# Rows for three sparse products kept in device memory as three two-byte parts, and gathered in that form

## The edit

The rows `u` in device memory become 3 x 256 two-byte values (top part, middle part, last part) in place of 256 four-byte ones. They are split in the turn that finishes the tile, by ScalarE and VectorE. The start of a product loads the parts of the 21 dense tiles in three transfers and computes none. A chunk is gathered as 1536 bytes a row, and is multiplied in three two-byte matmuls with a two-byte one-hot. The gathered rows sit in a ring of three half windows (15 chunks). In the first turn of a product the dense blocks and the chunks now run ahead of what is fed to TensorE. `sixes` writes out six turns in the loop body for the ring's numbers.

```diff
-    u_d = [dram(f"u{k}_rows", (NP, C)) for k in range(3)]
+    u_d = [dram(f"u{k}_rows", (NP, 3 * C), BF16) for k in range(3)]
...
+    RING, HW = 3, WIN // 2
...
-        rows = sb("rows", [P, 2, WIN, C])
-        hot = sb("hot", [P, WIN, P])
+        rows = sb("rows", [P, RING * HW, 3, C], BF16)
+        hot = sb("hot", [P, WIN, P], BF16)
...
+                def load_parts(g):
+                    some = slice(g * PG, (g + 1) * PG)
+                    sp.dma_start(parts_[:, some, :, :].rearrange("p t m c -> p t (m c)"),
+                                 u_d[k][g * PG * P:(g + 1) * PG * P].rearrange("(t p) c -> p t c", p=P)).then_inc(S[f"parts{g}"], 16)
...
-                for t in range(NT):
-                    if t >= 2:
-                        pool.wait_ge(S["chunked"], t - 1)
-                    for i in range(WIN):
-                        pool.indirect_dma_start(rows[:, t % 2, i, :], None, u_d[k],
-                                                bass.IndirectOffsetOnAxis(ap=cols[:, t * WIN + i:t * WIN + i + 1], axis=0)
-                                                ).then_inc(S[f"gathered{t % 2}"], 16)
+                for g in range(2 * NT):
+                    if g >= RING:
+                        pool.wait_ge(S["chunked"], g - RING + 1)
+                    for i in range(HW):
+                        c = g * HW + i
+                        pool.indirect_dma_start(wide(rows[:, c % (RING * HW), :, :]), None, u_d[k],
+                                                bass.IndirectOffsetOnAxis(ap=cols[:, c:c + 1], axis=0)
+                                                ).then_inc(S[f"gathered{g % RING}"], 16)
...
-                for j in range(KD):
-                    act.activation(parts_[:, j, 0, :], cur[:, j, :], ACT.Copy, scale=dinv[:, j:j + 1]).then_inc(S["p0"], 1)
-                    if j:
-                        middle(j - 1)
-                middle(KD - 1)
...
-                def next_rows(t, h):
+                def top_part(t, h):
...
-                    act.activation(u_row[:, h, :], tile_of(out, t), ACT.Copy, scale=dinv[:, ds(t, 1)]).then_inc(S["u_made"], 1)
+                    act.activation(u_row[:, h, 0, :], tile_of(out, t), ACT.Copy, scale=dinv[:, ds(t, 1)]).then_inc(S["u_top"], 1)
+
+                def middle_part(t, h):
+
+                    act.wait_ge(S["u_left"], t + 1)
+                    act.copy(u_row[:, h, 1, :], u_rest[:, :]).then_inc(S["u_mid"], 1)
...
+                def rest_part(t, h):
+
+                    dve.wait_ge(S["u_top"], t + 1)
+                    dve.scalar_tensor_tensor(u_rest[:, :], tile_of(out, t), dinv[:, ds(t, 1)], u_row[:, h, 0, :], ALU.mult, ALU.subtract
+                                             ).then_inc(S["u_left"], 1)
+
+                def last_part(t, h):
+
+                    dve.wait_ge(S["u_mid"], t + 1)
+                    dve.sem_inc(S["dve_turn"], 1)
+                    dve.tensor_tensor(u_row[:, h, 2, :], u_rest[:, :], u_row[:, h, 1, :], ALU.subtract).then_inc(S["u_made"], 1)
...
-                def gathered(t, h):
+                def gathered(t, h, uses, ring):
                     pe.wait_ge(S["hot_made"], t + 1)
-                    pe.wait_ge(S[f"gathered{h}"], (t - h) * (8 * WIN) + 16 * WIN)
-                    for i in range(WIN):
-                        ins = pe.matmul(bank[6 + h][:, 0:C], hot[:, i, :], rows[:, h, i, :], start=False, stop=i == WIN - 1)
-                    ins.then_inc(S["chunked"], 1)
+                    for b in range(2):
+                        r = (ring + b) % RING
+                        pe.wait_ge(S[f"gathered{r}"], uses[b] * (16 * HW) + 16 * HW)
+                        for i in range(HW):
+                            for m in range(3):
+                                ins = pe.matmul(bank[6 + h][:, 0:C], hot[:, b * HW + i, :], rows[:, r * HW + i, m, :], start=False,
+                                                stop=b == 1 and i == HW - 1 and m == 2)
+                        ins.then_inc(S["chunked"], 1)
...
-                def fed_dense(t, h, i):
+                def fed_dense(t, h, i, uses, ring):
...
+                    first = isinstance(t, int) and t == 0
+                    if first:
+                        dense(t, h, 0, KD)
+                        gathered(t, h, uses, ring)
+                        pe.wait_ge(S["l3_in"], 64)
+                        if k == 2:
+                            pe.wait_ge(S["w_in"], 64)
                     pe.wait_ge(S["norm"], i + 1)
```

More of the change, by code:

```diff
@@ L804, in phases @@
     turn(HALF, 1, False)
-    with eng.Fori(HALF // 2 + 1, NT // 2 - 1) as it:
+    for t in range(HALF + 1, HALF + 3):
+        turn(t, t % 2, False)
+    with eng.Fori(HALF // 2 + 2, NT // 2 - 1) as it:
         turn(it * 2, 0, False)
@@ L809, in phases, with sixes @@
         turn(t, t % 2, False)
+def sixes(eng, turn):
+    for t in range(6):
+        turn(t, t % 2, t // 2, [(2 * t + b) // 3 for b in range(2)], 2 * t % 3)
+    with eng.Fori(1, NT // 6) as it:
+        for j in range(6):
+            turn(it * 6 + j, j % 2, it * 3 + j // 2, [it * 4 + (2 * j + b) // 3 for b in range(2)], 2 * j % 3)
+    for t in range(NT // 6 * 6, NT):
+        turn(t, t % 2, t // 2, [(2 * t + b) // 3 for b in range(2)], 2 * t % 3)
 def norm_stats(dve, s, stats, mean, var, rstd, ready, rooted):
@@ L947, in turn @@
                     keep_blocks(t, h, (0, 1))
+                    if not first and (not isinstance(t, int) or t >= FIRST_U):
+                        middle(t - FIRST_U, h, 2)
                     act.wait_ge(S["v"], t + 1)
@@ L963, in _ @@
                 phases(act, turn)
+                for i in range(0, len(LEFT), 2):
+                    middle(NT - FIRST_U + i // 2, (i // 2 + 1) % 2, min(2, len(LEFT) - i))
             @block.vector
@@ L996, in edge_hot, with split_u, last_part @@
                                               ).then_inc(S["hot_made"], 1)
-                def scale_u(n, h, b):
-                    dve.wait_ge(S["w3kept"], n + 1)
+                def split_u(t, n, h, w):
+                    dve.wait_ge(S["w3kept"], t + w)
                     dve.sem_inc(S["dsteps2"], 1)
-                    dve.tensor_scalar(u_row[:, h, b, :], flat_b(n), col(dinv, n), None, ALU.mult).then_inc(S["u_made"], 1)
+                    for b in range(w):
+                        ins = dve.tensor_scalar(u_row[:, h, b, 0, :], flat_b(t + b), col(dinv, t + b), None, ALU.mult)
+                    ins.then_inc(S["u_top"], 1)
+                    dve.wait_ge(S["u_top"], n + 1)
+                    dve.sem_inc(S["dsteps2"], 1)
+                    for b in range(w):
+                        ins = dve.scalar_tensor_tensor(u_rest[:, b, :], flat_b(t + b), col(dinv, t + b), u_row[:, h, b, 0, :], ALU.mult, ALU.subtract)
+                    ins.then_inc(S["u_left"], 1)
+                def last_part(n, h, w):
+                    dve.wait_ge(S["u_mid"], n + 1)
+                    dve.sem_inc(S["dsteps2"], 1)
+                    dve.tensor_tensor(u_row[:, h, 0:w, 2, :], u_rest[:, 0:w, :], u_row[:, h, 0:w, 1, :], ALU.subtract).then_inc(S["u_made"], 1)
                 def finish_degrees():
@@ L1034, in turn @@
                     dve.scalar_tensor_tensor(t_k[:, h, :], KG[:, 0:C], 0.0, t_exp[:, :], ALU.max, ALU.add).then_inc(S["kdone"], 1)
+                    scaling = not first and not (isinstance(t, int) and t == HALF)
+                    if scaling:
+                        wait_past(dve, S[f"u_out{h}"], (t - (FIRST_U + h)) * 8)
+                        split_u((t - FIRST_U) * 2, t - FIRST_U, h, 2)
                     if not last(t):
@@ L1040, in turn @@
                             edge_hot(t, b)
-                    elif isinstance(t, int) and t == HALF:
+                    elif scaling:
+                        last_part(t - FIRST_U, h, 2)
+                    else:
                         finish_degrees()
[L1043 to L1047, removed]
                 phases(dve, turn)
-                for i, t in enumerate(LEFT):
-                    h = (i // 2 + 1) % 2
+                for i in range(0, len(LEFT), 2):
+                    h, n, w = (i // 2 + 1) % 2, NT - FIRST_U + i // 2, min(2, len(LEFT) - i)
                     dve.wait_ge(S[f"u_out{h}"], 16 * len(range(FIRST_U + h, NT, 2)))
-                    scale_u(t, h, i % 2)
+                    split_u(LEFT[i], n, h, w)
+                    last_part(n, h, w)
                 dve.wait_ge(S["base"], NT)
@@ L1235, in _, with load_adj, load_term, load_xt @@
                 every = lambda a: a.rearrange("(a n) -> a n", a=1).to_broadcast([P, C])
+                def load_adj(t, h):
+                    sp.dma_start(adj[:, h, :], v["adj_d"][:, ds(t * (KD * P), KD * P)]).then_inc(S[f"adj{h}"], 16)
+                def load_term(t, h):
+                    sp.dma_start(term[:, h, :], rowtile(term_d, t)).then_inc(S[f"term_in{h}"], 16)
+                def load_xt(t, h):
```

(83 more changed lines are left out.)

110 lines of the change are left out of this document (45 added, 65 removed).

## The computation

```python
deg_inv_sqrt = jnp.where(deg > 0, jax.lax.rsqrt(jnp.maximum(deg, 1e-30)), 0.0)
Lvals = -deg_inv_sqrt[row] * deg_inv_sqrt[col]
Lvals = jnp.where(row == col, Lvals + 1.0, Lvals)
def spmm(v):
    return jax.ops.segment_sum(Lvals[:, None] * v[col], row, num_segments=num_nodes)
out = jnp.matmul(x, weight[0])
Tx_1 = spmm(x)
out = out + jnp.matmul(Tx_1, weight[1])
for k in range(2, K + 1):
    Tx_2 = 2.0 * spmm(Tx_1) - Tx_0
    out = out + jnp.matmul(Tx_2, weight[k])
    Tx_0, Tx_1 = (Tx_1, Tx_2)
...
xn = _layernorm(x, axis=-1)
x = x + _L0_gnn_ref(xn, ...) + _L0_mix_ref(xn[None], ...)[0]
x = x + _L0_ffn_ref(_layernorm(x, axis=-1)[None], ...)[0]
```

## The kernel as it stood

| what | value |
|---|---|
| time, median of 3 runs | 3468.36 us (3467.06 to 3470.2) |
| the profiled execution's own time | 3465.7 us |
| its span in the profile | 3464.0 us |
| busy, share of the span: TensorE, its weight loads, GpSimd, VectorE, ScalarE | 89%, 77%, 52%, 48%, 26% |
| first and last dense matmul of the three products | 721.6 us, 2844.7 us |
| product 0: starts of the query product in two turns on end | 1003.72 us, 1017.11 us |
| product 1: starts of the chunk products two turns apart | 1800.08 us, 1827.99 us |
| 700 to 1430 us: GB/s, DMA share, granted TensorE clock | 180, 0.58, 0.96 |
| 1500 to 2200 us: the same | 168, 0.53, 0.97 |
| 2270 to 2960 us: the same | 143, 0.46, 0.96 |

### One profiled run, no edit

The page is one execution under the profiler, slowest core; times in us unless marked ns, Lnnn a source line. Parts: engine busy times, 40 slices in busy tenths (PEclk is TensorE's granted clock), DMA queues, the critical chain, the costliest instruction groups (busy, mean ns, idle before and its releaser), DMA issues. The chain is left out here.

```text
span 3464.0 us, 64791 instructions
## 1 busy us (share of the span) xinstructions
PE 3089.5 (89%) x22229; PEld 2668.6 (77%) x22229; DVE 1662.2 (48%) x3387; ACT 886.1 (26%) x2342; POOL 1805.4 (52%) x1764
## 2 busy tenths in 40 slices
PE   1846999979999999799999995999999995899985
PEld 1734665569999988698888885999999984799974
DVE  7887995554444444322222223444333337345446
ACT  4436557720000001200000002111111116233333
POOL 1001000067777775677777773666666653455550
PEclk9999999989999999899999997999999997999997
DMA  0032334555666564555555553555555532833336
GB/s 12 1 98 96 140 140 188 209 170 186 191 188 190 187 190 145 167 176 175 174 174 182 174 176 115 160 161 160 161 160 161 160 119 75 275 108 108 106 94 224
DMA packets 270545, 526.08 MB, mean 152 GB/s; under 512 B 45786, under 2 KB 173038, under 8 KB 270404
## 3 DMA queue, kind: packets, MB, share of 16 engines
q1 hardware_dynamic: 173524, 288.17, 24.6%
q0 software_dynamic: 81472, 222.21, 20.9%
q10 hardware_dynamic: 15408, 14.03, 1.9%
HBM read 407.87 MB, written 116.37 MB: 151 GB/s over the span
## 5 line engine op out<-in xcount | busy, mean ns | idle before, releaser
L1346 POOL DMA_INDIRECT prod_rows<-u_rows,cols x1470 | 1503.4, 1023 | 1053.5 <-issue 879.5
L1650 PE MATMUL bank<-prod_parts,prod_adj 128*128 128x256 bf16 x9261 | 1063.7, 273 | 4.1 <-DMA prod_adj<-adjacency 4.1
L1650 PEld LDWEIGHTS bank<-prod_parts,prod_adj 128*128 128x128 bf16 x9261 | 908.8, 98 | 118.5 <-DMA prod_adj<-adjacency 4.9
L1659 PE MATMUL bank<-prod_rows,prod_hot 128*128 128x256 f32 x2940 | 658.8, 379 | 0.0
L1659 PEld LDWEIGHTS bank<-prod_rows,prod_hot 128*128 128x128 f32 x2940 | 551.0, 190 | 71.4
L1553 DVE SCALAR_TENSOR_TENSOR rows_a<-bank,back,prod_term 128x256 f32 (+1 forms) x98 | 47.4, 484 | 544.6 <-PE bank L1659 544.6
L1553 DVE SCALAR_TENSOR_TENSOR rows_b<-bank,back,prod_term 128x256 f32 (+1 forms) x49 | 23.7, 484 | 524.3 <-PE bank L1659 524.3
L1459 DVE TENSOR_TENSOR prod_hot<-locs,iota 128x1280 f32<-128x1280 f32 (+1 forms) x147 | 218.2, 1485 | 8.0 <-issue 5.3
L2158 PEld LDWEIGHTS bank<-expert_col,expert_w_tile 128*128 128x128 f32 x1696 | 199.6, 194 | 6.7 <-issue 4.1
L2158 PE MATMUL bank<-expert_col,expert_w_tile 128*128 128x128 f32 x1696 | 200.4, 277 | 2.7 <-DVE expert_w_tile L2112 2.0
L2167 PE MATMUL bank<-expert_w,expert_hid_t 128*128 x848 | 200.8, 380 | 0.0
(11 more groups left out here) (410 smaller groups left out, 3939.8 us busy)
## 6 DMA issues: line engine op xcount, KB each, us to landing
prod_adj<-adjacency SPq DMA_DIRECT2D x147, 672.0 KB, 4.2
adjacency<-first_made SPq DMA_DIRECT2D x49, 672.0 KB, 3.0
prod_rows<-u_rows,cols POOLq DMA_INDIRECT x1470
expert_w<-in_L_ffn_w SPq DMA_DIRECT2D x32, 512.0 KB, 7.3
expert_b<-in_L_ffn_b ACTq DMA_DIRECT2D x106, 128.0 KB, 3.8
term_rows<-first_t_term SPq DMA_DIRECT2D x49, 256.0 KB, 2.0
prod_t_col<-xt_rows SPq DMA_DIRECT2D x98, 128.0 KB
prod_term<-term_rows SPq DMA_DIRECT2D x98, 128.0 KB, 2.3
```

Of the source, the lines that this page charges most:

```text
L1346: pool.indirect_dma_start(rows[:, t % 2, i, :], None, u_d[k], bass.IndirectOffsetOnAxis(ap=cols[:, t * WIN + i:t * WIN + i + 1], axis=0)). ...
L1650: ins = pe.matmul(bank[6 + h][:, 0:C], adj[:, h, j * P:(j + 1) * P], parts_[:, j, m, :], start=j == 0 and m == 0, stop=False)
L1659: ins = pe.matmul(bank[6 + h][:, 0:C], hot[:, i, :], rows[:, h, i, :], start=False, stop=i == WIN - 1)
```

## Expected

TensorE was taken to set the turns of all three products, with GpSimd close behind and limiting the gain. Savings of 5 + 25 + 48 + 12 = 90 us gave 3378 us, range 3335 to 3435.

## Measured

Change in run time: -2.2%.

The kernel takes 3392.94 us, median of 3 runs (3387.64 to 3393.74), against 3468.36 us: a ratio of 0.978, 95% interval 0.9761 to 0.9799. The profiled execution's span is 3392.0 us against 3464.0, 72.0 us less.

A forecast was written before the change was run, and what follows sets the result against it.

The forecast's parts named there:

- Product 2: Turns of product 2: GpSimd idles 3.0 us a pair, so TensorE's whole saving is kept, 49 x 1.0, near 48 us.
- Product 0: Turns of product 0: gathers already follow without a gap, so only 0.1 us a turn is gained, 5 us.
- only one held gather a turn: Product 0: one gather is held while VectorE makes the one-hot, 1.66 us in place of 0.95; the added subtract may hold another.
- Product 1: Turns of product 1: GpSimd's idle 1.24 us a pair caps the gain at about 1.2 us, less some hold-up: 25 us.
- The starts: Start of each product: parts are loaded, not made; the 12.98 us wait moves behind useful work; 4 us each, 12 in all.
- The way to a slower kernel: VectorE's two-input operations hold GpSimd up 1.48 and 0.4 us a turn, making every turn 14.4 us, about 3530 us; slower 0.08.

## Looking back

### Why the prediction came near in its sum and missed in two of its terms

The kernel took 75.4 us less by the medians; 90 us less were forecast, from four terms.

**The main cause.** The kernel became faster because TensorE, which set the turns of products 1 and 2, spends about 1.04 us less a turn on the ten chunks (13.40 us of work a turn in product 0 before, 12.36 after). Products 1 and 2 took 43.4 and 48.9 us less. With one matmul a chunk added again (1.09 us a turn, measured where TensorE waits for nothing) and all else as in the change, they took 45.6 and 51.3 us more, which is the whole gain. That run left the ring of half windows in place. Its TensorE turn is 0.05 us longer than before, its two products 2.2 and 2.4 us longer than before, so the ring alone gave nothing. Whether it is needed to keep GpSimd up with the shorter turns was not tried.

**Product 2, forecast 48 us for TensorE's full saving: 48.9 over 47 of its 49 turns.** GpSimd had 75.6 us of waiting for TensorE in it and still has 20.8.

**Product 0, forecast 5 us because GpSimd's gathers already fill the turn: 1.8.** The mechanism holds. Ten gathers at 1.031 us and 0.30 us of issue make 13.31 us, and the turn is 13.36, while TensorE's own work went down to 12.36. With the one-hot made only once a product, so without VectorE's comparison of 1.48 us in the later turns, the mean gather fell to 0.956 us and the turn to 12.53. With rows of 1024 bytes in place of 1536 the turn was 13.46, so neither the bytes nor their landing set it. The trace of before gave the condition away: gathers with nothing but 0.30 us of issue between them.

That the 1.8 us lie under the forecast 5 is no more than the spread. With the attention's weights loaded first, which changes nothing in these turns, product 0 took 5.3 us less than before. With most of the 3.5 us between the two runs go two waits of GpSimd, 1.96 and 1.98 us, for half windows that TensorE gave back late at its lower clock; the other run has no such wait.

The forecast named only one held gather a turn. Before, there were two, 1.66 us under the one-hot and 1.12 us under another two-input operation; after, there is mostly one, of 1.87 us on the mean. So the mean gather stayed at 1.03 us by a balance of two changes that the forecast didn't contain.

**Product 1, forecast 25 us, at most 1.2 us a pair of turns: 43.4, or 1.85 a pair.** This term was sized too small. The forecast took GpSimd's idle time as the whole of what it could give, with the hold-ups unchanged or longer. The idle time did go, from 35.9 to 8.0 us over the product. But the hold-ups shrank too: the mean gather fell from 1.030 to 1.003 us, 0.54 us in twenty gathers. Together that is 1.19 + 0.54 = 1.73 us a pair, near the measured 1.85. So GpSimd nearly kept up: TensorE waited only 2.1 us for gathers in the whole product, against 31.2 in product 0. A held gather ends 0.82 us behind VectorE's comparison wherever it starts, so how long it is held depends on where in the comparison it starts. That the starts moved because the turn's length changed is argued, not shown. Product 2 shows the other direction: its mean went from 1.000 to 1.036 us, into idle time, and cost nothing.

**The starts, forecast 4 us less each, 12 in all: 21.1 us more in front of product 0, 4.5 less ahead of product 1, 1.5 more ahead of product 2.** This step failed in its sign. The forecast looked at the wait behind the MLP's input, which only products 1 and 2 have, and carried it over to product 0. There the new loads of the parts (three of 1.4 MB) went into the queue ahead of the weights that TensorE needs first, and it waited 24.8 us for them, where before it had waited 15.4 us for VectorE. With the weights and the first tiles of transposed rows loaded first that wait was 1.6 us and the second chunk product started 9.0 us earlier.

The other 12 us remain, and most of them are not the loads. In that run too the product's first matmul starts 8.6 us later than before, ahead of every wait for a load. About 6 of these 8.6 us are already lost when the block ahead ends: the forecast had no term for that block, in which the rows of product 0 are now split into parts. Its turns became longer just where it splits them (about 7.44 us in place of 7.17); that the splitting is the cause was not tried. The remaining 3.4 us lie behind the first matmul, where TensorE waits 10.8 us for the parts themselves, which before were made on the core.

In products 1 and 2 the wait behind the MLP's input went as forecast, from 13.0 to 1.1 us in product 1. But there the waits for the parts came to 24.4 and 24.3 us, and product 2 waited 9.6 us more for a one-hot, so the two starts together gained 3 us in place of 8.

The two misses run against each other: 18 us more from product 1, and 30 us less from the starts. The rest is 3 us less from product 0, 1 us more from product 2, and 4 us lost behind the last chunk product, for which the forecast had no term and whose cause stays open. That the sum came within 15 us is in this part luck. The way to a slower kernel that the forecast named, VectorE's two-input operations holding GpSimd up by 1.9 us in every turn, didn't come about. The added subtract stands right behind the one-hot, and the gather held by the one-hot ended 0.82 us behind it, just as before without the subtract, so the subtract added no wait of its own there.

### What to carry to other kernels

When the engine that sets a turn gets shorter work, add up the next engine's turn with its hold-ups and issue time, and count the gain only down to that; here ten gathers of 1.33 us, issue included, kept 1 us a turn from one product of three. Hold-ups that come from two instructions meeting are not a constant: they moved by 0.03 to 0.04 us a gather in either direction when the turns changed. And where computed data become loaded data, look at what else waits in the same queue: the small loads that the first instructions need belong ahead of the large ones. Look also at the block that now makes the data: here it gave up about 6 us.

### What the runs showed of the hardware

GpSimd's indirect gathers are held up by a VectorE operation with two inputs in SBUF: 0.95 us alone, and up to 2.27 us when one starts under the comparison of 1.48 us. In the kernels before and after, all 258 gathers that took 1.3 us or more within the three stretches ended 0.80 to 0.84 us behind the comparison. Under a reciprocal of 1.75 us, with one input, none of the gathers that started in product 0 took more than 0.95 us. The Trainium skill (SBUF — State Buffer, Who interferes with whom) has the same split: with two SBUF inputs VectorE contends with a GpSimd instruction that reads SBUF, with one, outside the two-port modes, it doesn't. The Trainium skill (SBUF — State Buffer, Who interferes with whom) also infers that a two-input operation leaves descriptor generation alone. For gathers, which take their row numbers from SBUF, the runs show otherwise: without the comparison their mean in product 0 fell from 1.031 to 0.956 us.

A gather's cost on GpSimd did not depend on the length of its rows: 0.95 us and 0.30 us of issue for 128 rows of 1024 and of 1536 bytes alike, where no two-input operation held it.

After TensorE had waited 3.20 us for a gather in product 0, its granted clock was 0.50, the lower of its two levels (1.2 GHz): 15 matmuls took 3.38 us, where 30 take 3.44 at full clock. So that wait cost more than its own length, and it came back to GpSimd as a wait of 1.96 us for a late buffer.
